# Fixed expert tiles of 112 slots, and overflow tiles that four experts share

### What does this kernel compute?

```python
E, FF, TOPK, HID = 16, 384, 2, 192

def moe_ffn(x2d, w_router, w_gate_up, w_down):       # x2d: 832 x 192
    logits = x2d @ w_router
    probs = softmax(logits, axis=-1)
    vals, idx = top_k(probs, TOPK)
    vals = vals / sum(vals, axis=-1, keepdims=True)
    combine = sum(one_hot(idx, E) * vals[..., None], axis=1)
    out = zeros_like(x2d)
    for e in range(E):
        gate, up = split(x2d @ w_gate_up[e], 2, axis=-1)
        h = silu(gate) * up
        out = out + combine[:, e:e + 1] * (h @ w_down[e])
    return out
```

### What was edited?

The fixed tile of an expert has 112 slots. What is over 112 goes, in quarters of 32 slots, to tiles of 128 slots that hold four quarters, each with its own expert. Matmuls of a shared tile run on tiles of the tensor engine 32 columns wide, one for each quarter. The weights of the four experts are loaded from DRAM a second time, by SyncE, into the places of four experts that are done. The lists are worked out after the first expert's product instead of ahead of it.

```diff
-SLOT_TILES = (TOPK * TOKENS + E * 127) // 128
-MOST = (TOKENS + 127) // 128
+TILE = 112
+QUARTER = 32
+SHARED = 128 // QUARTER
+LEVELS = (TOKENS - TILE + QUARTER - 1) // QUARTER
+QUARTERS = (TOPK * TOKENS - TOPK * (TILE - QUARTER + 1)) // QUARTER
...
-LISTED = STEPS - E
+LISTED = (QUARTERS + SHARED - 1) // SHARED
+STEPS = E + LISTED
...
+        def gu_at(m):
+            return GU0 + (E - 1 - m) * 3 * FF
+        def places(j):
+            first = SHARED * ((j - E) % SHARED)
+            return range(first, first + SHARED)
+        def load_shared(eng, j):
+            eng.wait_ge(y_done, SHARED * (j - E) + SHARED if j < E + SHARED else j - SHARED + 1)
+            done = shared_in[(j - E) % SHARED]
+            for n, m in enumerate(places(j)):
+                listed = SHARED * (j - E) + n
+                e = eng.value_load(ei[0:1, listed:listed + 1], min_val=0, max_val=E - 1)
+                eng.dma_start(big[:, m * 3 * D:(m + 1) * 3 * D], wdn[:, bass.ds(e * (3 * D), 3 * D)]).then_inc(done, 16)
+                e = eng.value_load(ei[0:1, NL + listed:NL + listed + 1], min_val=0, max_val=E - 1)
+                eng.dma_start(big[:, gu_at(m):gu_at(m) + 3 * FF], wgu[:, bass.ds(e * (3 * FF), 3 * FF)]).then_inc(done, 16)
...
             for n in range(LATE):
                 sp.wait_ge(late_in[n], 32)
+            sp.wait_ge(eid_ready, 1)
             used = tiles_used(sp)
+            for j in range(E, STEPS):
+                with sp.If(used > j):
+                    load_shared(sp, j)
...
-                pool.indirect_dma_start(parts, bass.IndirectOffsetOnAxis(ent_rows[:, 1, j:j + 1], 0),
-                                        xy[:, j * D:j * D + D], None).then_inc(y_out, 16)
+                pool.indirect_dma_start(parts, bass.IndirectOffsetOnAxis(ent_rows[rows_of(j), 1, j:j + 1], 0),
+                                        xy[rows_of(j), j * D:j * D + D], None).then_inc(y_out, 16)
...
-                last = act.activation(xT, ps[6][:, 0:256], ACT.Copy)
-                if j >= E:
-                    for half in range(2):
-                        rows = slice(64 * half, 64 * half + 64)
-                        last = act.activation(xT_ends[rows, 128 * half:128 * half + 128],
-                                              ps[6][rows, 128 * half:128 * half + 128], ACT.Copy)
-                last.then_inc(xT_ready, 1)
+                act.activation(xT.rearrange("p (c n) -> p c n", c=2)[:, :, rows_of(j)],
+                               ps[6][:, 0:256].rearrange("p (c n) -> p c n", c=2)[:, :, rows_of(j)],
+                               ACT.Copy).then_inc(xT_ready, 1)
...
+            def over_lists():
+                then(dve.tensor_scalar(parts_used[:, :], ramp[0:1, 0:LISTED], float(SHARED), een[0:1, E - 1:E],
+                                       ALU.mult, ALU.is_lt))
+                then(dve.tensor_reduce(ef[:, 2 * NL:], parts_used[:, :], AX.X, ALU.add))
+                dve.tensor_scalar(ef[:, 2 * NL:], ef[:, 2 * NL:], float(E), None, ALU.add)
+                then(dve.tensor_tensor(le, een[0:1, :].unsqueeze(1).to_broadcast([1, NL, E]),
+                                       ramp[0:1, 0:NL].unsqueeze(2).to_broadcast([1, NL, E]), ALU.is_le))
+                e0, e1 = [ef[:, NL * n:NL * n + NL] for n in range(2)]
+                then(dve.tensor_reduce(e0, le, AX.X, ALU.add))
+                then(dve.tensor_scalar(e0, e0, float(E - 1), None, ALU.min))
+                then(dve.tensor_scalar(e1, e0, -1.0, float(E - 1), ALU.mult, ALU.add))
+                dve.tensor_copy(ei[:, :], ef[:, :]).then_inc(eid_ready, 1)
...
                 if j == 1:
+                    over_lists()
+                if j == 2:
                     over_tiles()
-                if j == 2:
+                if j == 3:
                     over_payload()
-                if j in (3, 4):
-                    over_spots(j - 3)
+                if j in (4, 5):
+                    over_spots(j - 4)
...
-                        mm(banks[half][c][:, 0:128], big[:, b:b + 128], xT[:, 128 - 128 * half:256 - 128 * half],
-                           start=False, stop=True)\
+                        mm(banks[half][c][:, 0:TILE], big[:, b:b + 128],
+                           xT[:, 128 - 128 * half:128 - 128 * half + TILE], start=False, stop=True)\
                             .then_inc(done, 1)
-            def gate_and_up_wide(e):
+            def gate_and_up_shared(j):
+                for half in range(2):
+                    rows = slice(64 * half, 64 * half + 64)
+                    for n, m in enumerate(places(j)):
+                        at = 128 * half + QUARTER * n
+                        mm(ps[2 * half][QUARTER * n:QUARTER * n + QUARTER, 0:FF], xT[rows, at:at + QUARTER],
+                           big[rows, gu_at(m) + 2 * FF:gu_at(m) + 3 * FF],
+                           start=True, stop=False, tile_position=(64 * half, QUARTER * n))
                 for half, done in enumerate((gate_done, up_done)):
-                    mm(ps[2 * half][:, 0:FF], xT_ends[:, 128 * half:128 * half + 128],
-                       big[:, bass.ds(e * (3 * FF) + (GU0 + 2 * FF), FF)], start=True, stop=False)
-                    mm(ps[2 * half][:, 0:FF], xT[:, 128 - 128 * half:256 - 128 * half],
-                       big[:, bass.ds(e * (3 * FF) + (GU0 + FF * half), FF)],
-                       start=False, stop=True).then_inc(done, 1)
+                    for n, m in enumerate(places(j)):
+                        at = 128 - 128 * half + QUARTER * n
+                        last = mm(ps[2 * half][QUARTER * n:QUARTER * n + QUARTER, 0:FF], xT[:, at:at + QUARTER],
+                                  big[:, gu_at(m) + FF * half:gu_at(m) + FF * half + FF],
+                                  start=False, stop=True, tile_position=(0, QUARTER * n))
+                    last.then_inc(done, 1)
...
             def step(j):
...
+                    pe.wait_ge(shared_in[(j - E) % SHARED], ((j - E) // SHARED + 1) * 32 * SHARED)
+                    gate_and_up_shared(j)
```

More of the change, by code:

```diff
@@ L58 @@
                   ("group_of_row", G), ("turn", 4 * S), ("before", 128), ("ones", 128),
-                  ("unrouted", 1), ("steps", MOST), ("less", E * E),
+                  ("unrouted", 1), ("levels", LEVELS), ("tiles", LISTED), ("less", E * E),
                   ("ramp", 128), ("fold", 2 * E), ("rows", 2 * KT * 2), ("apart", STEPS)):
@@ L285, in wide @@
             return xt_flat[0:rows, a:a + n]
-        over_step = wide(E * (MOST - 1)).rearrange("p (e m) -> p e m", e=E)
+        scratch = at[0]
+        over_step = wide(E * LEVELS).rearrange("p (e m) -> p e m", e=E)
         lessed = wide(E * E).rearrange("p (e f) -> p e f", e=E)
-        le = wide(LISTED * E, 1).rearrange("p (j e) -> p j e", e=E)
+        over_rank = wide(2 * KT * LISTED).rearrange("p (a m) -> p a m", m=LISTED)
+        end = at[0]
+        at[0] = scratch
+        le = wide(LISTED * SHARED * E, 1).rearrange("p (j e) -> p j e", e=E)
+        assert at[0] <= end
+        at[0] = scratch + E * LEVELS
         chosen = wide(2 * KT * E).rearrange("p (a e) -> p a e", e=E)
-        over_rank = wide(2 * KT * (MOST - 1)).rearrange("p (a m) -> p a m", m=MOST - 1)
+        at[0] = end
         pay_over = wide(2 * KT * 2 * E).rearrange("p (a v e) -> p a v e", v=2, e=E)
@@ L298, in build_tower @@
         een = sb("expert_end", [128, E])
-        ef = sb("lists_f", [1, 2 * LISTED + 1])
-        ei = sb("lists", [1, 2 * LISTED + 1], I32)
+        first_at = sb("first_overflow_slot", [128, E])
+        NL = LISTED * SHARED
+        ef = sb("lists_f", [1, 2 * NL + 1])
+        ei = sb("lists", [1, 2 * NL + 1], I32)
+        parts_used = sb("shared_tiles", [1, LISTED])
         first_in, consts_in, early_in = sem("first_in"), sem("consts_in"), sem("early_in")
         late_in = [sem(f"late_in{n}") for n in range(LATE)]
-        x_zeros = sem("x_zeros")
         bias_in = sem("bias_in")
@@ L352, in build_tower @@
         ohs_ready, ranks_done, ranks_read = sem("ohs_ready"), sem("ranks_done"), sem("ranks_read")
+        cnt_ready = sem("cnt_ready")
         sum_set, gates_set, eid_ready = sem("sum_set"), sem("gates_set"), sem("eid_ready")
@@ L360, in build_tower @@
         over_read, over_in = sem("over_read"), sem("over_in")
+        shared_in = [sem(f"shared_in{n}") for n in range(SHARED)]
         res_out = sem("res_out")
@@ L363, in build_tower, with rows_of @@
         xtr_done, xT_ready = sem("xtr_done"), sem("xT_ready")
+        def rows_of(j):
+            return slice(0, TILE if j < E else 128)
         gate_done, up_done, sg_ready, hT_ready = sem("gate_done"), sem("up_done"), sem("sg_ready"), sem("hT_ready")
@@ L645, in _ @@
                 gather_ahead(j)
-            pool.wait_ge(eid_ready, 1)
-            used = tiles_used(pool)
             for j in range(E):
                 scatter_y(j)
+                if j + AHEAD == E + 1:
+                    pool.wait_ge(eid_ready, 1)
```

(69 more changed lines are left out.)

35 lines of the change are left out of this document (13 added, 22 removed).

### What does the profiler show before the change?

The page is one execution under the profiler, slowest core; times in us unless marked ns, Lnnn a source line. Parts: engine busy times, 40 slices in busy tenths (PEclk is TensorE's granted clock), DMA queues, the critical chain, the costliest instruction groups (busy, mean ns, idle before and its releaser), DMA issues.

```text
span 279.5 us, 5713 instructions
## 1 busy us (share of the span) xinstructions
PE 245.4 (88%) x2283; PEld 219.5 (79%) x2283; DVE 141.0 (50%) x376; ACT 91.9 (33%) x253; POOL 98.6 (35%) x102
## 2 busy tenths in 40 slices
PE   8988988899798999698999979987999999999910
PEld 8886877788697878687999979877899899996610
DVE  0166935767834766644746775364464333331205
ACT  0928742314523016412612212203333233333400
POOL 4035001296021395021347022217567455522220
PEclk9999999999999999999999979999999999999975
DMA  7603895005001005001000000354999211210036
GB/s 273 276 2 113 331 416 219 0 0 227 2 0 25 0 15 212 2 0 26 0 0 4 0 2 2 76 155 117 370 370 356 88 47 54 59 42 27 18 106 205
DMA packets 11169, 29.63 MB, mean 106 GB/s; under 512 B 1700, under 2 KB 5908, under 8 KB 10884
## 3 DMA queue, kind: packets, MB, share of 16 engines
q1 hardware_dynamic: 8116, 23.74, 23.3%
q0 software_dynamic: 1872, 3.84, 4.7%
q10 hardware_dynamic: 1152, 1.64, 1.7%
HBM read 25.33 MB, written 3.88 MB: 105 GB/s over the span
## 4 chain that ended last, share of the span: by engine, by line
PE 51%; DVE 16%; POOL 14%; issue 11%; ACT 4%; DMA 3%; POOLq 0%; DVEq 0%; ACTq 0%
PE banks L1486 6%; PE banks L1419 5%; PE banks L1615 5%; PE banks L1297 4%; POOL experts L573 4%; POOL parts L634 4%; PE banks L1436 3%; PE banks L1639 3%; PE banks L1609 3%; PE banks L1506 3%; POOL rstd_a L528 2%; DVE experts L908 2%; POOL front L628 2%; PE banks L1345 2%; POOL experts L578 2%
## 5 line engine op out<-in xcount | busy, mean ns | idle before, releaser
L634 POOL DMA_INDIRECT parts<-front,entry_rows x19 | 20.2, 1064 | 31.4 <-DVE front L1235 31.1
L1419 PE MATMUL banks<-experts,front 96*96 96x208 f32 x160 | 29.3, 339 | 1.3 <-DVE experts L1015 1.3
L1419 PEld LDWEIGHTS banks<-experts,front 96*96 96x96 f32 x160 | 25.9, 163 | 4.0 <-DVE experts L1015 2.0
L573 POOL TENSOR_TENSOR experts<-experts 96x416 f32<-96x416 f32 x20 | 23.6, 1187 | 13.3 <-DVE experts L1015 13.3
L1015 DVE TENSOR_TENSOR experts<-banks,constants 96x416 f32<-96x416 f32 x40 | 21.4, 581 | 11.3 <-PE banks L1419 5.9
L528 POOL TENSOR_TENSOR rstd_a<-variance_a,constants 128x2 f32<-128x2 f32 (+1 forms) x8 | 6.9, 860 | 55.5 <-DVE variance_a L901 36.3
L1615 PE MATMUL banks<-probs_by_key,experts 128*128 128x128 f32 x192 | 25.7, 284 | 0.0
L1615 PEld LDWEIGHTS banks<-probs_by_key,experts 128*128 128x128 f32 x192 | 22.6, 191 | 1.9
L628 POOL DMA_INDIRECT front<-moe_in,entry_rows x20 | 19.5, 975 | 12.4 <-issue 5.2
L1287 PE MATMUL banks<-constants 128*128 128x96 f32 x188 | 23.4, 276 | 0.0
L1639 PE MATMUL banks<-experts,probs_by_key 128*128 128x192 f32 (+1 forms) x114 | 22.0, 329 | 0.7 <-ACT probs_by_key L857 0.7
(11 more groups left out here) (208 smaller groups left out, 452.2 us busy)
## 6 DMA issues: line engine op xcount, KB each, us to landing
experts<-wgu SPq DMA_DIRECT2D x6, 768.0 KB, 5.6
experts<-wgu SPq DMA_DIRECT2D x8, 576.0 KB, 9.9
patches<-xp SPq DMA_DIRECT2D x6, 384.0 KB, 5.3
experts<-wdn SPq DMA_DIRECT2D x1, 2304.0 KB, 13.1
experts<-wdn SPq DMA_DIRECT2D x8, 288.0 KB, 6.7
front<-fw SPq DMA_DIRECT2D x1, 1840.0 KB, 6.9
front<-fw SPq DMA_DIRECT2D x1, 776.0 KB, 9.0
attended<-xp SPq DMA_DIRECT2D x2, 384.0 KB, 7.5
```

Source lines behind the costliest of these rows:

```text
L573: pool.tensor_tensor(to, w.tmp[:, n % 2, :, 0], w.tmp[:, n % 2, :, 1], ALU.add).then_inc(rope_add, 1)
L634: pool.indirect_dma_start(parts, bass.IndirectOffsetOnAxis(ent_rows[:, 1, j:j + 1], 0), xy[:, j * D:j * D + D], None).then_inc(y_out, 16)
L1419: last = mm(w.ps[(2, 3, 0)[n % 3]][0:C, CT * e:CT * e + CT], wqk2[:, k, (n + 4) % 5, e, :], real(w.fTb, k), start=(k == 0), stop=(k == 1))
```

### How fast was the old version?

| What | Value |
|---|---|
| median of 3 runs (lowest to highest) | 280.55 us (279.51 to 281.08) |
| the profiled execution | 281.31 us, its span 279.5 us, mean granted TensorE clock 0.976 |
| TensorE matmuls busy | 245.4 us, 88% of the span |
| VectorE busy | 141.0 us, 50% |
| ScalarE busy | 91.9 us, 33% |
| GpSimd busy | 98.6 us, 35% |
| scatters of the parts (line 634) | 19, that is 16 fixed tiles and 3 overflow tiles |
| highest DMA rate of a slice while the last experts' weights arrive | 370 GB/s |
| an expert's gate and up weights, its down weights | 576 KB, 288 KB |

### Faster or slower?

Change in run time: +1.4%.

The changed kernel takes 283.81 us (median of 4 runs, 283.53 to 284.75), the kernel before 280.03 us beside it (median of 4, 279.11 to 281.08); the ratio is 1.014, with an interval of 1.009 to 1.019. The forecast was 276.0 us.

The account below looks back on a forecast made before the run. The tensor engine was taken to bound the expert stage. The sum was 280.6 - 1.9 (steps) - 0.2 (slot tables) + 0.9 (lists) - 4.4 (one tile and copies), plus 1 for branches and waits: 276.0 us, range 271.0 to 281.5 us.

Parts of the forecast that it names:

- the last term of the sum: Final addition to the forecast time: 1 us for branches and waits.
- The rest of the sum: Terms before branches and waits: 280.6 - 1.9 - 0.2 + 0.9 - 4.4 us.
- Two shared tiles: Overflow stage: two shared tiles, or three, where three tiles run now; with two, 4.1 us and 0.3 us of copies go.
- Matmuls on 32-column tiles: Shared tiles: these matmuls overlap, 32 records of 128 columns in 1.01 us, so a tile costs what an overflow tile does.
- The strongest way that the prediction named for a slower kernel: Nine quarters or more make three tiles, 384-column matmuls overlap in part, 1 us more each: 283 us; chance of slower 0.18.
- The expert step: Sixteen fixed-tile steps on the tensor engine: 112 columns at an estimated 122 ns a matmul save 0.12 us each, 1.9 us.
- The chain of lists: Vector engine, between two experts' products: about 3.3 us where 1.8 us is free; the tensor engine feels 0.9 us.
- second load of weights: A shared tile's 3.5 MB takes some 9.5 us at 370 GB/s and can start 35 us before it is needed.

Follow-up runs that it names:

- the nested kernel: The changed kernel with the nesting, one jump past unused shared tiles, on all five engines: 274.85 us, ratio 0.984 (0.979 to 0.988).

### Why was the prediction wrong?

**The main cause: the tensor engine's walk past code that it does not execute.** The changed kernel lists twelve possible shared tiles and these inputs use two. After its last matmul at 259.2 us the tensor engine still has ten blocks of code to leave, one branch for each; the execution ends at 281.8 us, some 8 us after the outputs are stored. With the blocks of the tensor engine nested, so that one branch leaves them all, the kernel takes 275.2 us instead of 283.8; the same nesting on the other four engines leaves it at 283.6 us. With the ten branches kept but the code of most unused blocks cut to a filler matmul it takes 274.2 us, so the branches themselves are cheap and the code between them is what costs.

What the traces show of the how: in the 22.6 us behind the last matmul six pieces of instructions of some 16 KB come in one by one, the last two with no other transfer beside them. With two blocks fewer, four come in 15.2 us; with twelve unused blocks more in the kernel before, six come in 21.6 us. In all three they lie 3.5 to 3.7 us apart on the mean, whether there are some two blocks to a piece or 3.5, so the walk goes by pieces of code and not by branches. Each of the last two is itself moved within a slice of 0.57 us. The Trainium skill, "Runtime: NRT & Kernel Launch", section "Instruction fetch mechanics", says that fetching ahead is sequential and that a taken branch to a page that is not held has to wait until that page is fetched. The trace agrees in the pieces that come one by one, six of them until the end; the wait itself has no row in it and is argued. The Trainium skill, "Advanced Engine Details and Errata", section "Control Flow Timing", gives about 108 ns for a compare and branch; ten of them would be 1.1 us by an estimate from that figure, and here ten took 22.6 us, so that figure cannot be used for a branch over a long block.

**The step that failed** is the last term of the sum, "1 us for branches and waits". It took the branches for a small addition to the path of the last tile, whereas leaving ten unused blocks took 22.6 us and ended behind the output stores, at a cost of 8.6 us (283.8 against 275.2). It should have been worked out as an end of its own, beside that of the output stores. In the kernel before the same walk was there and hidden: nesting its nine unused blocks changed nothing (280.0 against 280.4 us). A block there holds 18 matmuls and one of the changed kernel 48, because most matmuls of a shared tile are split in four, one for each quarter. So the changed kernel starts its walk 7 us earlier, at 259.2 against 266.6 us in the two profiles, and still ends it later. Lengthening the old walk from 9 to 21 blocks made the kernel before 8.4 us slower, 288.0 us, at 1.03 us for a block.

**The rest of the sum held**: without the walk the change gives 275.2 us where 276.0 was forecast, though two terms in it were off. That it comes so close is partly luck: the steps were credited with 1.1 us too much, and the 1 us set aside for branches and waits, for which the runs show nothing once the blocks are nested, offsets it.

- Two shared tiles, as expected, one tile less: an empty third tile brought 4.1 to 4.3 us back, against 4.1 forecast.
- Matmuls on 32-column tiles were to overlap at 384 columns as they did at 128, and they do: the gate and up matmuls of a shared tile of four experts take 2.24 us, those of an overflow tile of one expert took 2.58, and the whole tile costs 4.20 us against 4.11. The strongest way that the prediction named for a slower kernel, three shared tiles with partial overlap, did not happen; that its 283 us lies near the measured 283.8 is a coincidence.
- The expert step was mis-sized. It was to fall by 0.12 us, worked out on a line between a matmul of 96 columns and one of 128; it fell by 0.05, from 3.60 to 3.55 us, and the twelve large matmul records went from 1.53 to 1.52 us. So the sixteen steps gave 0.8 us where 1.9 were counted. The 116 ns for 96 columns had been read from a row of twenty weight loads (2.31 us) of filler matmuls, and the line through it did not carry over to the expert's matmuls. With 128 slots in the fixed tiles and the blocks nested, the kernel was 1.2 us slower by the medians, 276.0 against 274.9 us.
- The chain of lists took 3.1 us where 3.3 were forecast, and held the tensor engine up by 0.6 us instead of 0.9. With the lists worked out later, after the sixth and the eighth expert's product, that wait is gone, but the second load of weights starts 11 us later and a shared tile waits 0.9 us for it.
- The second load of weights, 6.8 MB, was to be hidden and is: without it the nested kernel takes 274.7 us against 274.9.

A trap in the two profiles: the early part, which the change hardly touches, is 2 us shorter in the profile after. Little of that is the change. In the profile before, a stretch of the second attention block ran at half the clock and lost 1.7 us, as the last section shows; the medians, not the two spans, carry the comparison.

### What carries over to other kernels?

Where a loop of unknown length is laid out as one conditional block for each possible turn, the unused blocks cost by the length of their code; here that was shown for the tensor engine alone. Nesting them, so that the first failed condition leaves all of them, took the cost away: 283.8 became 275.2 us. Such a walk leaves no row in a timeline; look for an end of the span that lies behind the last useful row, and for pieces of instructions that still arrive there, and before a forecast count the code that an engine has to pass once it is done.

### What did the runs show of the hardware that was not expected?

Passing over ten blocks of 48 matmuls took 22.6 us and over 21 blocks of 18 matmuls 21.6 us: some 2.3 and 1.0 us for a branch that is not followed by any work. Both times go with the six pieces of instructions that arrive in each, one every 3.5 to 3.7 us on the mean. How much of a piece's time is waiting for DMA and how much is something else stays open; the profile has no rows for it.

A matmul that loads 128x128 stationary values hardly gains from moving 112 columns in place of 128: 1.52 against 1.53 us for twelve records.

In some of the profiled executions the granted clock halves for a short time in the middle of the work. The windows view of the kernel before (busy time of PE, PEld, DVE, ACT and POOL, then the granted clock, DMA share and GB/s):

```profile
156.00:162.80 6.80, 5.11 (x102) 4.73 (x101) 6.15 (x14) 1.93 (x3) 0.88 (x1) 1.00 0.01 2
162.80:166.40 3.60, 3.52 (x15) 3.36 (x16) 3.26 (x9) 0.52 (x1) 0.62 (x1) 0.62 0.00 0
```

And the kernel after, over windows that start with the same instructions:

```profile
155.70:162.50 6.80, 5.10 (x103) 4.71 (x101) 6.15 (x14) 1.93 (x3) 0.87 (x1) 1.00 0.01 2
162.50:166.10 3.60, 3.54 (x75) 3.15 (x78) 3.08 (x9) 0.52 (x1) 0.62 (x1) 1.00 0.00 0
```

The same matmuls of the output projection, first before, then after:

```profile
163.63 3.87 PE L1486 MATMUL banks<-front,attended 128*128 128x192 f32 x12
...
163.28 2.19 PE L1532 MATMUL banks<-front,attended 128*128 128x192 f32 x12
```

The engine did the same ahead of it in both, 5.1 us of work in 6.8 us, and only one of them fell, from 2.4 to 1.2 GHz (a mean of 0.62 over the stretch). Twelve matmul records of the output projection took 3.87 us there and 2.19 us in the other. The 1.7 us are not made good. The changed kernel with ten listed tiles does the same work up to the last matmul as the changed kernel; its profile shows the fall at the same place (0.50 from 164 us on), the other does not, and its last matmul ends at 261.3 us against 259.2. So the fall belongs to the execution and not to the kernel.
